# Cross attention of a decoder layer: scalings, high parts and logits on ScalarE, a new order on all engines, and the products for the sums straight behind the value products

**Profiler page.** The page is one execution under the profiler, slowest core; times in us unless marked ns, Lnnn a source line. Parts: engine busy times, 40 slices in busy tenths (PEclk is TensorE's granted clock), DMA queues, the critical chain, the costliest instruction groups (busy, mean ns, idle before and its releaser), DMA issues.

```text
span 1127.2 us, 26614 instructions
## 1 busy us (share of the span) xinstructions
PE 1068.3 (95%) x8525; PEld 895.5 (79%) x8525; DVE 892.1 (79%) x2149; ACT 677.7 (60%) x1435; POOL 642.8 (57%) x837
## 2 busy tenths in 40 slices
PE   6999988899999999999999999999999998999997
PEld 5888876677867777787787777778778776999997
DVE  7999996898789779779878877977986795655555
ACT  6999996566656656656665665665666564322221
POOL 4886774375685575676567657567656556300101
PEclk9999999999999999999999999999999999999999
DMA  3000011232222222222222222222222223000000
GB/s 94 7 7 12 7 30 25 62 95 64 58 55 67 61 59 64 67 50 65 64 58 60 61 65 55 65 66 52 54 62 58 61 55 101 1 10 6 6 10 10
DMA packets 47939, 54.38 MB, mean 48 GB/s; under 512 B 9152, under 2 KB 38848, under 8 KB 47680
## 3 DMA queue, kind: packets, MB, share of 16 engines
q1 hardware_dynamic: 47392, 52.50, 18.7%
q10 hardware_dynamic: 416, 0.20, 0.1%
HBM read 9.57 MB, written 1.05 MB: 9 GB/s over the span
## 4 chain that ended last, share of the span: by engine, by line
PE 66%; DVE 16%; issue 9%; ACT 5%; POOL 3%; DMA 0%; DVEq 0%; POOLq 0%; SPq 0%; ACTq 0%
PE ps L1216 9%; PE ps L1182 7%; PE ps L1205 6%; PE ps L1206 6%; PE ps L1650 5%; DVE xkeys L1051 4%; DVE xlow L1070 3%; ACT probs L525 3%; PE ps L1223 3%; PE ps L1631 3%; PE ps L1632 3%; PE ps L1633 3%; PE ps L1230 2%; PE ps L678 2%; PE ps L1171 2%
## 5 line engine op out<-in xcount | busy, mean ns | idle before, releaser
L1000 ACT ACTIVATE xprobs<-ps 128x1024 f32<-128x1024 f32 x192 | 197.2, 1027 | 189.0 <-PE ps L1206 188.7
L1070 DVE TENSOR_REDUCE xlow<-ps 128x1 f32<-128x768 f32 x256 | 243.2, 956 | 75.2 <-PE ps L1182 72.2
L940 POOL TENSOR_TENSOR xhalves<-xprobs 128x1024 f32<-128x1024 f32 x64 | 153.6, 2400 | 234.3 <-ACT xprobs L1000 233.7
L1205 PE MATMUL ps<-xq_both,xkeys 128*128 128x256 f32 x768 | 198.4, 292 | 12.3 <-DVE xkeys L1051 10.0
L1206 PE MATMUL ps<-xq_low,xkeys 128*128 128x256 f32 x768 | 191.5, 282 | 0.0
L1216 PE MATMUL ps<-xprobs,xvals 128*64 128x256 f32 x1536 | 179.9, 383 | 1.1 <-ACT xprobs L1000 1.1
L1205 PEld LDWEIGHTS ps<-xq_both,xkeys 128*128 128x128 f32 x768 | 145.1, 189 | 20.3 <-DVE xkeys L1051 12.5
L944 POOL TENSOR_TENSOR xhalves<-xhalves,xprobs 128x1024 f32<-128x1024 f32 x64 | 154.9, 2420 | 6.9 <-ACT xprobs L1000 2.6
L1182 PE MATMUL ps<-xkeys,xq_edge 128*128 128x512 f32 (+1 forms) x512 | 141.2, 357 | 11.4 <-DVE xkeys L1051 6.6
L1216 PEld LDWEIGHTS ps<-xprobs,xvals 128*64 128x64 f32 x1536 | 104.9, 137 | 55.6 <-ACT xprobs L1000 1.3
L1206 PEld LDWEIGHTS ps<-xq_low,xkeys 128*128 128x128 f32 x768 | 145.4, 189 | 0.0
(11 more groups left out here) (250 smaller groups left out, 2543.0 us busy)
## 6 DMA issues: line engine op xcount, KB each, us to landing
xkeys<-xkeys SPq DMA_DIRECT2D x128, 192.0 KB, 2.9
xq_both<-xq_edge SPq DMA_DIRECT2D x256, 64.0 KB, 2.0
ctx_in<-in_ctx SPq DMA_DIRECT2D x8, 256.0 KB, 3.2
w_rest<-in_L_ffn_w SPq DMA_DIRECT2D x2, 768.0 KB, 5.7
raw_kv<-in_L_xattn_Wkv SPq DMA_DIRECT2D x1, 1024.0 KB, 5.4
out<-state SPq DMA_DIRECT2D x8, 128.0 KB, 1.8
x_in<-in_x SPq DMA_DIRECT2D x7, 128.0 KB, 2.1
xkeys<-bar SPq DMA_DIRECT2D x48, 2.0 KB, 1.7
```

Of the source, the lines that this page charges most:

```text
L940: pool.tensor_tensor(halves[:, :, :, :], probs[:, n % 2, 0, :, :, :], probs[:, n % 2, 1, :, :, :], ALU.add).then_inc(summed_up, 1)
L1000: nc.scalar.activation(probs[:, n % 2, part, :, :, :].rearrange("p h j q -> p (h j q)"), slot(slots.place("ST", b, i)), ACT.Exp, scale=-1. ...
L1070: dve.tensor_reduce(low[:, n % 2, t, at:at + 1], slot(slots.place("S", b, i), KEYS), AX.X, ALU.min).then_inc(low_ready, 1)
L1205: nc.tensor.matmul(o, keys[:, (n + 1) % 3, h, BOTH, cols], q_both[:, n % 2, h, :], start=True, stop=False)
```

**Timings so far.**

| what | value |
| --- | --- |
| time, median of 3 runs | 1133.22 us (1130.79 to 1135.32) |
| the profiled execution, its time and its span | 1129.01 us, 1127.2 us |
| TensorE matmuls busy | 1068.3 us, 95% of the span |
| VectorE busy | 892.1 us, 79% |
| ScalarE busy | 677.7 us, 60% |
| GpSimd busy | 642.8 us, 57% |
| 465 to 585 us of the cross attention: matmuls, VectorE, ScalarE, GpSimd busy | 117.36, 98.84, 72.82, 73.62 us of 120 |
| waits of matmuls for another engine, 320 to 920 us, the four largest entries together | 18.0 us |

**Reference program.**

```python
x = _layernorm(x + self_attention(x))
x = _layernorm(x + cross_attention(ctx_1024, x, mask))
x = _layernorm(x + experts(x))

# cross attention: x is the context, latents are the tokens
xn, ln_lat = layer_norm(x, g1, b1), layer_norm(latents, g2, b2)
q = ln_lat @ Wq
k, v = split(concat([xn, ln_lat], axis=1) @ Wkv)
weight = softmax(where(mask, (q * scale) @ (k * scale).T, neg))
out = (weight @ v) @ Wout
```

**Patch.** The two scalings of the state (NORM1, NORM2) and that of all six token blocks (NORMED) go from VectorE, where they were "subtract the mean, multiply by the root", to ScalarE as one activation with a scale and a bias; for the bias GpSimd makes one more small tensor, `shift`, in each chain. The high part of the normalized keys (`y_hi`) is no longer copied by VectorE from `y`: ScalarE makes it from PSUM, beside `y`. The same goes for the high part of the transposed state (`xt_hi`), and the router's logits are read from PSUM by ScalarE. The first batch's state scalings, its NORMED and the last batch's steps stay on VectorE. All engines get new order numbers; SUM (5.681 before) comes at 4.584, right behind PV at 4.58.

```diff
     pe_order = Order(B, UNITS, {
-        "K": by_pair(-7.42), "Q": by_pair(-8.1), "S": by_pair(-6.78, -6.42, -4.22, -3.57), "MT": by_pair(-0.87),
-        "ST": by_pair(0.11, 1.39, 3.15), "V": by_pair(-0.67), "PV": by_pair(4.65), "SUM": by_pair(5.681),
-        "OUT": [36.33], "TC": [-12.51], "TX": [-14.9]}, beyond=("TX", "TC"), without=(("TX", 0), ("TC", 0)))
+        "K": by_pair(-7.42), "Q": by_pair(-8.7), "S": by_pair(-7.29, -6.51, -5.46, -3.59), "MT": by_pair(-3.2),
+        "ST": by_pair(-1.83, -0.78, 1.75), "V": by_pair(-2.19), "PV": by_pair(4.58), "SUM": by_pair(4.584),
+        "OUT": [36.45], "TC": [-14.2], "TX": [-14.26]}, beyond=("TX", "TC"), without=(("TX", 0), ("TC", 0)))
     dve_order = Order(B, UNITS, {
-        "K": by_pair(-6.4, -5.71), "Q": by_pair(-7.22), "S": by_pair(-5.5, -5.27, -4.79, -2.41),
-        "DIVIDE": by_pair(6.76), "OUT": [37.43], "NORMED": [-21.02, -20.47, -18.77, -16.88, -16.72, -14.55],
-        "BAR": [-12.9], "Y": [-11.45], "STATS": [-31.45, -31.01, -29.39, -27.44, -27.24, -27.23], "NORM1": [-23.26, -23.14],
-        "NORM2": [47.5], "XHI": [51.05], "LOGITS": [51.95]})
+        "K": by_pair(-6.39, -6.35), "Q": by_pair(-6.61), "S": by_pair(-6.14, -6.03, -4.61, -3.16),
+        "DIVIDE": by_pair(6.92), "OUT": [37.42],
+        "BAR": [-12.9], "STATS": [-31.26, -29.43, -28.49, -28.06, -27.89, -26.71], "RESTATS": [-19.98]})
     act_order = Order(B, UNITS, {
-        "K": by_pair(-6.39), "Q": by_pair(-7.79), "V": by_pair(-0.71), "LOW": by_pair(-1.34),
-        "EXP": by_pair(1.53, 2.1, 3.04), "TC": [-12.38], "TX": [-13.99]}, beyond=("TX",), without=(("TX", 0), ("TC", 0)))
+        "K": by_pair(-6.9), "Q": by_pair(-7.42), "V": by_pair(-0.42), "LOW": by_pair(-1.16),
+        "EXP": by_pair(-0.28, 0.57, 2.97),
+        "NORM1": [-23.69], "NORMED": [-15.67, -14.19, -14.05, -13.38, -13.23, -13.18], "NORM2": [46.82], "TC": [-12.47], "TX": [-13.1]}, beyond=("TX", "TC"), without=(("TX", 0), ("TC", 0), ("NORM1", 0), ("NORMED", 0)))
     pool_order = Order(B, UNITS, {
-        "FOLD": by_pair(2.9, 4, 4.08),
-        "Y": [-9.81], "N1": [-27.38, -26.88, -26.5, -26.24, -25.96], "N2": [-23.55, -23.54, -22.9, -22.12, -21.37], "N3": [37.68, 37.77, 37.88, 37.89, 38.78], "XLO": [54.5]})
+        "FOLD": by_pair(1.68, 3.58, 4.11),
+        "Y": [-11.86], "N1": [-27.3, -26.73, -26.3, -26, -25.96], "N2": [-20.19, -18.78, -18.53, -17.95, -17.71], "N3": [39.22, 39.89, 41.09, 41.18, 42.5], "XLO": [60]})
...
+                pool.tensor_scalar(shift, total, -0.5, None, ALU.mult)
                 pool.tensor_scalar(mean, total, 0.5, None, ALU.mult).then_inc(link, 1)
...
-                pool.tensor_tensor(root, root, fix, ALU.mult).then_inc(scaled, 1)
+                pool.tensor_tensor(root, root, fix, ALU.mult).then_inc(link, 1)
+                pool.wait_ge(link, b * LINKS + 8)
+                pool.tensor_tensor(shift, shift, root, ALU.mult).then_inc(scaled, 1)
...
                 nc.scalar.activation(y[:, lo:hi], source, ACT.Identity,
                                      scale=gb[:, g:g + 1], bias=gb[:, g + 1:g + 2]).then_inc(ready, 1)
+                nc.scalar.activation(y_hi[:, par, lo:hi], source, ACT.Identity,
+                                     scale=gb[:, g:g + 1], bias=gb[:, g + 1:g + 2]).then_inc(yh_done, 1)
...
+                nc.scalar.activation(r.xt_hi[:, b - 2, :], slot(slots.place("TX", b, 0), S, BANK), ACT.Copy
+                                     ).then_inc(r.xh_done, 1)
+            if kind == "TC" and b >= 2:
+                act.wait_ge(full["TC"], b + 1)
+                nc.scalar.activation(r.logits[:, (b - 2) * T:(b - 1) * T, :],
+                                     slot(slots.place("TC", b, 0), T * E, BANK).rearrange("p (t e) -> p t e", t=T),
+                                     ACT.Copy).then_inc(r.logits_out, 1)
+            if kind == "NORM1":
+                act.wait_ge(scaled1, b + 1)
+                for j in range(T):
+                    tokens, at = state[:, b * T + j, :], CT + j
+                    nc.scalar.activation(tokens, tokens, ACT.Identity, scale=moments[5][:, at:at + 1],
+                                         bias=moments[6][:, at:at + 1]).then_inc(half_renewed, 1)
+            if kind == "NORMED":
+                if i == 0:
+                    act.wait_ge(full["TX"], b)
+                    act.wait_ge(full["TC"], b)
+                    act.wait_ge(y_split, b)
+                    act.wait_ge(scaled2, b + 1)
+                src = ctx_in[:, par, i, :] if i < CT else state[:, b * T + i - CT, :]
+                nc.scalar.activation(normed[:, i, :], src, ACT.Identity, scale=moments[5][:, i:i + 1],
+                                     bias=moments[6][:, i:i + 1]).then_inc(normed_ready, 1)
+            if kind == "NORM2" and b < B - 1:
+                act.wait_ge(r.scaled, b + 1)
+                for j in range(T):
+                    tokens = state[:, b * T + j, :]
+                    last = nc.scalar.activation(tokens, tokens, ACT.Identity, scale=r.moments[5][:, j:j + 1],
+                                                bias=r.moments[6][:, j:j + 1])
+                last.then_inc(r.renormed, 1)
...
-            if kind == "Y":
-                dve.wait_ge(yc_ready, b + 1)
-                dve.wait_ge(yx_ready, b + 1)
-                dve.tensor_copy(y_hi[:, par, :], y[:, :]).then_inc(yh_done, 1)
...
-            if kind == "XHI" and b < B - 1:
-                dve.wait_ge(r.xt_copied, b + 1)
-                dve.tensor_copy(r.xt_hi[:, b, :], r.xt[:, par, :]).then_inc(r.xh_done, 1)
-            if kind == "LOGITS" and b < B - 1:
-                dve.wait_ge(full["TC"], b + 3)
-                dve.tensor_copy(r.logits[:, b * T:(b + 1) * T, :],
-                                slot(slots.place("TC", b + 2, 0), T * E, BANK).rearrange("p (t e) -> p t e", t=T)
-                                ).then_inc(r.logits_out, 1)
```

More of the change, by code:

```diff
@@ L267, in _ @@
                                B - 2: steps(emit, "NORM1", 2, 4, 1),
-                               last: steps(emit, "NORMED", KT, 2, 0.5) + steps(emit, "Y", 1, 13, 1)
+                               last: steps(emit, "NORMED", KT, 2, 0.5)
                                + steps(emit, "BAR", 1, 5.2, 1),
@@ L274, in _ @@
                                        B: steps(more, "H", r.AHEAD, 5.5, 0.25)},
-                                done=("STATS", "NORM1", "NORMED", "BAR", "Y"), left=[("NORM2", last), ("XHI", last), ("LOGITS", last), ("Q", 0, 0),
-                                      ("K", 0, 0), ("K", 0, 1)])
+                                done=("STATS", "BAR"), left=[("RESTATS", 0), ("Q", 0, 0), ("K", 0, 0), ("K", 0, 1)])
                 e.dve_order.run(more, left=ahead, between={0: [(4.25, lambda: emit("NORM2", last, last % 2, 0)),
@@ L315, in between_stages @@
     r.gates = sb(mem, "gates", [P, tiles, E])
-    r.moments = [sb(mem, "r_" + n, [P, T]) for n in ("gap", "total", "var", "fix", "mean", "root")]
+    r.moments = [sb(mem, "r_" + n, [P, T]) for n in ("gap", "total", "var", "fix", "mean", "root", "shift")]
     r.measured, r.renormed = sem("r_measured"), sem("r_renormed")
@@ L401, in taken @@
         if kind in FIRST_CROSS:
-            return m.y_ready[kind], 1
+            return m.y_ready[kind]
         if kind == "PT":
@@ L731, in cross_early @@
     e.stats = sb(mem, "xstats", [P, KT, 6])
-    e.moments = [sb(mem, "x_" + n, [P, KT]) for n in ("gap", "total", "var", "fix", "mean", "root")]
+    e.moments = [sb(mem, "x_" + n, [P, KT]) for n in ("gap", "total", "var", "fix", "mean", "root", "shift")]
     e.powers = sb(mem, "x_powers", [P, 2, KT])
@@ L788, in cross_attention @@
     half_renewed = sem("x_half_renewed")
-    LINKS = 7
+    LINKS = 8
     normed_ready = sem("x_normed_ready")
@@ L807, in cross_attention @@
     added = sem("x_added")
-    m.y_ready = {"TX": yx_ready, "TC": yc_ready}
+    m.y_ready = {"TX": (yh_done, 1), "TC": (yh_done, 2)}
     PAIRS_ALL = B * PAIRS
@@ L814, in taken @@
         if kind == "TX" and batch >= 2:
-            return r.xt_copied, batch - 1
+            return r.xh_done, batch - 1
         if kind == "TC" and batch >= 2:
             return r.logits_out, batch - 1
+        if kind in ("TX", "TC"):
+            return yh_done, 2 * batch + (1 if kind == "TX" else 2)
         semaphore, per, steps = {
-            "TC": (yc_ready, 1, 1), "TX": (yx_ready, 1, 1), "K": (k_lo_done, XH, 2), "V": (v_ready, PAIRS, 1),
+            "K": (k_lo_done, XH, 2), "V": (v_ready, PAIRS, 1),
             "S": (low_ready, UNITS, 1), "ST": (exp_done, PARTS * PAIRS, 1), "OUT": (added, 1, 1)}[kind]
@@ L858, in chain @@
         def chain(b, group, measures, results, link, scaled):
-            gap, total, var, fix, mean, root = results
+            gap, total, var, fix, mean, root, shift = results
             me, ve, mo, vo = (measures[:, :, i] for i in (1, 2, 4, 5))
@@ L930, in emit @@
             if kind == "Y":
-                pool.wait_ge(yh_done, b + 1)
```

(7 more changed lines are left out.)

**Estimate beforehand.** The prediction took TensorE to bound the cross attention, its matmuls busy 117.36 of 120 us. Its terms, -13 - 10 + 3, gave about -20 us, so 1113 us, between 1100 and 1129.

**Outcome.** Change in run time: -2.4%.

The changed kernel took 1105.82 us (median, 1102.92 to 1106.19) beside 1132.01 us of the kernel before: a ratio of 0.976, 95% interval 0.973 to 0.980, so 26 us less. The profiled execution of the changed kernel took 1102.92 us and has a span of 1101.1 us.

What follows compares the result with a forecast made beforehand.

Steps and rivals of the forecast that it cites:

- SUM straight behind PV: Cross attention on TensorE: SUM's products directly after PV's, with same-shape weights, save 0.21 us a pair, 13 us over 64 pairs.
- the turn to 64-column weights: TensorE in the cross attention: a pair of S products followed by SUM takes 0.44 us instead of 0.35, costing 0.09.
- its own extra of 0.12 us: SUM's four products on TensorE take 0.59 us, while four of PV's take 0.47: 0.12 more.
- the premise that the path stays TensorE's own sequence: Cross attention: TensorE bounds it, so only the matmuls' cost in their new sequence and their few microseconds of waits count.
- what SUM waits for: GpSimd's totals are ready in time: about 5 us of other products and PV stand between the last ST part and SUM.
- this gain over 64 pairs: The 0.21 us a pair from SUM's place on TensorE, taken over 64 pairs as 13 us.
- taking the scalings off VectorE: Beside the batch changes: moving scalings from VectorE to ScalarE ends about half of TensorE's 18.0 us of waits, 10 us.
- new waits by the tighter turn of the PSUM places: TensorE's matmuls: tighter reuse of the three PSUM places may bring new waits that give back 3 us.
- The strongest way to the other side: S, V and ST reuse PSUM places sooner after ScalarE's read-outs: 0.5 us more waiting a pair, 32 us, about 1142 us.

**Why the forecast's total came close, and where its steps missed.**

The main cause: the change brings 26 us by two things of about the same size in time. The moves to ScalarE (the scalings, the high parts and the logits), alone on the old order, gave 14.6 us (1116.0 us against 1130.6). All of it lies at the batch changes, where TensorE waited for VectorE: from 320 to 920 us the waits for the keys' low part fell from 9.5 to 2.0 us, and a steady pair of heads, away from the batch changes, stayed at 10.61 us. The other 12 us or so come from SUM (the products of the totals with ones) straight behind PV (the value products) in a new order, and neither half of that pays by itself: SUM moved on the old order gave 0.0 us (1130.7), the new order with SUM apart from PV took 1117.6 us, no less than the moves alone, and both together take 1105.8.

In a batch in the middle of the stage the account is: 93.75 us before; 90.80 with the moves; 91.95 with the rest of the new order; 89.96 with SUM behind PV. Seven such batches make 27 us.

- The forecast said that SUM straight behind PV pays neither the turn to 64-column weights nor its own extra of 0.12 us: 0.21 us a pair, 13 us in all. The size held in the new order: 0.28 us in a pair, and the kernel with SUM put apart again was 12 us slower, 14 by the ratios to before. The parts differ: PV takes 2.64 instead of 2.74 us, which the forecast did not count, SUM 0.53 instead of 0.59, half of its extra, and the S (first logits) that had SUM behind it 0.35 instead of 0.44. What failed is the premise that the path stays TensorE's own sequence. With SUM moved alone, these products saved as much and the pair took 10.65 us, because VectorE's division of the value products by the sums then ended at 473.32 and Q (the queries' product), which needs the bank that the division reads, started at 473.47. With Q put later as well, the next limit was a PSUM place that ScalarE's EXP (the exponentials) reads (10.46 us a pair, 1126.3 us). The forecast counted what SUM waits for, and not who waits for the steps that SUM pushes back.
- The forecast took this gain over 64 pairs. It is 56: K (the keys' product) and PV fall on the same place in the order, and in one pair of each batch rounding puts K between PV and SUM, where two waits of 0.46 and 0.41 us follow.
- The forecast said that taking the scalings off VectorE ends about half of the waits, 10 us. The mechanism was right and the term too small: the moves alone gave 14.6 us, and 2.95 us in each undisturbed batch, which makes some 21 us for seven. On the old order 6.4 us of that were lost once, where ScalarE stood at NORMED (the scaling of the token blocks) for 3.26 us until GpSimd had `shift`, with EXP behind it: TensorE waited 2.8 us and then ran some 6 us at half the clock. The change's later place for NORMED avoids that wait. It is also why the gains did not add up on the old order: with the moves, SUM behind PV and Q later the kernel took 1114.7 us, and in each of five batches TensorE waited 1.11 us for EXP behind NORMED.
- The forecast said that new waits by the tighter turn of the PSUM places give back 3 us. The new order without SUM's move does cost something beside the moves alone, 1.15 us a batch or 8 us over seven. It isn't the turn of the places in every pair, as was argued: the steady pair is at 10.58 us, and the loss stands around the pair where K has come behind PV. From the PV before it to the PV after it that kernel takes 26.31 us where the moves alone take 24.78, and S waits 1.05 us there for K's high part.
- The strongest way to the other side was 0.5 us more of waiting in each pair, 1142 us. It did not occur: steady pairs take 10.30 us without a listed wait. A slip of one step would have done it and more: with K behind SUM in every pair S waited 1.08 us for K's high part, a pair took 12.56 us and the kernel 1258.2.

So the total, 1113 us forecast and 1105.8 measured, came out by a term that was right under a condition that the forecast didn't name (SUM), one that was too small (the moves), and a deduction of another cause that was too small as well. In these terms, from the batches, the change comes to -14 - 21 + 8, about -27 us, where the forecast had -13 - 10 + 3; that two of the errors, -11 and +5, partly cancel is luck.

The Trainium skill, "TensorEngine Tiling (Array Packing)", Key Properties, says that changing the tiling mode "drains the TensorE". The intervals here fit that: between products with 128 and with 64 columns of weights a turn cost 0.09 to 0.11 us each way, and a whole detour for SUM 0.25 to 0.28. That the cost is such a drain, no run shows.

What stays open: which further numbers of the new order make room for the sequence was not taken apart, and neither a kernel with K ahead of PV in all eight pairs of a batch nor the old order with NORMED alone put later was tried.

**What to carry to other kernels.**

Keep products with the same weight shape in one run, but before counting the gain, follow each step that is pushed back to the engines that read its result and to the step that waits for those: a saving on a busy TensorE is handed back at the next place with less slack than the saving. Where an engine is busy 97% of a stage, look at the intervals between its instructions rather than at listed waits, as waits of 0.05 and 0.25 us were not listed here. Work moved to a less busy engine also needs its own place in that engine's list: at the old number a step that waits holds up everything behind it.

**What the runs showed of the hardware.**

Short waits can cost more than their length. In the kernel with K behind SUM in every pair, some pairs with waits of 1.1 and 0.4 us were followed by 3 us at half the clock (1.2 instead of 2.4 GHz), in which a 256-column matmul took 0.21 us instead of 0.12; other pairs with the same waits were not. With the moves alone on the old order, one wait of 2.8 us was followed by 6 us at half the clock. In the kernel before, whose listed waits in this stage were 1.7 us at most, no such stretch shows. Two stretches of the kernel with K behind SUM in every pair (us, then busy us and instructions of matmuls, weight loads, VectorE, ScalarE and GpSimd, the granted clock, the DMA share and GB/s):

```profile
521.10:524.40 3.30, 3.26 (x15) 3.26 (x16) 3.18 (x6) 1.03 (x1) 0.04 (x1) 0.52 0.48 120
525.00:531.00 6.00, 6.00 (x51) 4.47 (x49) 2.96 (x5) 3.48 (x5) 5.40 (x3) 1.00 0.21 45
```

The same scaling of a 128x128 tile took 0.48 us on ScalarE and between 0.86 and 1.54 us on VectorE in this stage.
